# A fused sequence mixer and mixture-of-experts kernel: the pieces of a step placed anew in the five engines' queues

### Which function is being tuned?

```python
xz = x @ in_proj_w.T;  xc, z = split(xz)            # 256 + 256 channels
u  = causal_conv(xc, conv_w, 4 taps) + conv_b
dt = clip(sigmoid(u @ dt_w.T + dt_b), 1e-4, 1)
A  = -exp(A_log);  Bm = u @ B_w.T;  Cm = u @ C_w.T    # 16 states
# for each token:
state = exp(clip(dt * A, -5, 5)) * state + dt * B * u + 1e-6
y     = sum(state * C) + D * u
out   = (y * silu(z)) @ out_w.T
# experts, on the normalised x + out
shared = (silu(xt @ sg_w.T) * (xt @ su_w.T)) @ sd_w.T
w      = top-2 of sigmoid(xt @ router_w.T + bias), normalised
routed = sum_e w[:, e] * ((silu(xt @ wg[e].T) * (xt @ wu[e].T)) @ wd[e].T)
x + shared + routed
```

### Which lines change?

Each table holds the same names as often as before, in another order. Nothing else of the file differs. Below are the tables of the steady step and those of the end for three engines; the tables of the first step and the other two of the end are reordered in the same way.

```diff
 PE_SLOTS = (
-    "h U N yb0 G i0 U i1 h", "N G i0 X G i1 U G U", "yb1 U i0 N h G X xnT h", "i1 u0 i0 N X v0 N i1 op",
-    "i0 h X i1 N u1 G N i0", "X h i1 U U v1 h i0 X", "xn2T G i1 dt0 X f0 h U i0", "dt1 N f1 i1 h logit i0 G N",
-    "X i1 U U i0 X bc N i1", "h G h X i0 G i1 z0 G", "U N N G i0 z1 U cT i1", "U N i0 X G X h rank N",
-    "i1 h X wT0 U i0 wT1 i1 N", "G h G U i0 i1 N h X", "G U X X i0 h i1")
+    "G h U N G i0 i1 N X", "h yb0 G i0 i1 yb1 N G X", "h U U U U i0 N U xnT", "h G i1 u0 i0 v0 X i1 N",
+    "op N i0 X X h i1 u1 X", "h i0 G i1 v1 h U i0 i1", "xn2T G h dt0 f0 X N N i0", "i1 U dt1 f1 h logit i0 X i1",
+    "G U bc i0 X G X N N", "i1 z0 N h i0 G h i1 G", "i0 z1 U X U U N cT G", "U G i1 i0 h X X N rank",
+    "N i1 X wT0 h X i0 U wT1", "i1 G N h G U N i0 i1", "h G X U i0 i1 h")
 DVE_SLOTS = (
-    "C stats1 Q s0 s1 t0 t1 P s0 s1", "Q Q t0 t1 yd0 Q s0 t0 Q s1", "P yd1 P t1 P s0 t0 P s1 t1",
-    "s0 t0 C s1 t1 C x1 C C Q", "s0 t0 s1 C Q stats2 C P t1 s0", "s1 C t0 t1 s0 C t0 P s1 t1",
-    "s0 P t0 s1 t1 lg s0 r t0 s1", "C Q r P r t1 Q s0 Q r", "t0 r s1 Q r C P t1 r s0", "P r r t0 r s1 r t1 s0 r",
-    "P C t0 r C s1 r P r t1", "r s0 r r Q r r r t0 r", "P s1 r t1 Q r s0 r C r", "s1 t0 t1 C P r Q s0 s1 r",
-    "t0 t1 P C r Q Q")
+    "stats1 Q C s0 s1 t0 t1 P s0 s1", "P Q t0 t1 C yd0 C s0 s1 Q", "t0 Q yd1 C P t1 s0 C t0 s1",
+    "P t1 P s0 t0 s1 t1 x1 s0 s1", "C t0 Q C Q P C t1 stats2 C", "s0 s1 t0 t1 P s0 Q s1 t0 t1",
+    "s0 s1 t0 t1 P lg r s0 r t0", "r s1 P r t1 r C Q Q s0", "r t0 r s1 r t1 r P s0 Q", "r t0 C P r s1 s0 r C t1",
+    "r t0 P r P r s1 r s0 r", "r t1 r P r C r t0 Q r", "s1 r t1 r C s0 r s1 r t0", "Q r Q Q P Q C Q t1 C",
+    "s0 r s1 t0 t1 P r")
 ACT_SLOTS = (
-    "V d V e0 e1 d", "x V x X xnT d", "x d X E V E", "x E E X u0 E", "d x X x V V", "x X u1 X x xn2T",
-    "V X dt0 dt1 E d", "d sig d E V X", "E x x E E x", "X V d bc V d", "x z0 V X E z1", "X cT E V d d", "x V X d V E",
-    "E wT0 E wT1 d X", "d X V x x x", "V E d X X")
+    "e0 V d x x e1", "V V d E V x", "xnT d E x u0 X", "X d E E E X", "X d X d V x", "d x d x d E", "X E d V u1 X",
+    "x E E xn2T V dt0", "dt1 sig X V d x", "bc x x X V x", "V z0 X V E V", "E z1 X d E cT", "x X d E E X",
+    "wT0 X x V wT1 V", "d V d X d E", "x E x V X")
 POOL_SLOTS = (
-    "C c c c d", "d ln1 S c S", "gate0 c gate1 d d", "d S S C C", "c d C c d", "ln2 S c d C", "S clip0 S c d",
-    "C C S c d", "c C S clip1 S", "S c d S C", "C d C c S", "S d C C w0", "C w1 d c C", "c c C d S", "S d")
+    "c d C c d", "d ln1 S C c", "S c gate0 c C", "c gate1 d d c", "C S S d d", "ln2 C S c S", "c S S S d",
+    "d c S c C", "C C d S d", "clip0 C C clip1 c", "C d d w0 c", "d S w1 c S", "S c c C C", "C d S d C", "C S")
 SP_SLOTS = (
-    "W c c O W O", "W Y W W T c", "c T W Y W O", "c Y c O T Y", "T T c Y c c", "O xl W T Y O", "c T Y Y T Y",
-    "T W c O c T", "W W O Y T Y", "W cs c T T O", "O T O Y c Y", "W W O O Y Y", "W c W Y T T", "O O O c")
+    "O O c W c c", "T W Y W W c", "W W T Y c O", "T Y O c W W", "c c T Y T T", "Y Y O Y c T", "Y c W c T T",
+    "Y T c O c T", "xl W W W T O", "O cs Y Y O W", "O O W T c O", "Y O T O Y W", "W c O Y T c", "Y O Y T")
...
 PE_LAST = (
-    "N U h X yb0", "yb1 G G X N", "X U op G N", "U U xn2T G N", "X N logit G U", "X N rank X U", "G U X G N",
-    "X X N G U", "N G U N U", "G X U X X", "N N G G U", "N U X X N", "X G U N G", "X U G G N", "U")
+    "G h X U yb0", "G N N U G", "U U yb1 N op", "N X U xn2T X", "G logit X N N", "G X rank U N", "G X X U X",
+    "G X U G N", "U G U N X", "N G U N G", "N X U X G", "U N X G X", "N U X G N", "G U U X G", "N")
 DVE_LAST = (
-    "yd0 C Q yd1 Q C", "s0 P x1 Q stats2 P", "P C P Q C lg", "s1 r r r r r", "r C r r r Q", "r Q r r r C",
-    "r Q r r r r", "r r C P C r", "r Q r r r P", "Q r r C Q r", "r P P C P P", "P C Q Q Q C", "Q P C P P Q",
-    "P P C Q C C")
+    "C P Q Q yd0 yd1", "P C s0 x1 P s1", "C stats2 P Q lg Q", "r r r C r r", "r r P Q r C", "Q r r r r Q",
+    "Q C C r r r", "r r r P C r", "r r C r r r", "Q r r Q r P", "r P r C P Q", "P C P Q C P", "C P Q C P Q",
+    "Q C P Q C P")
 ACT_LAST = (
-    "e0 Y V X e1", "E X E V V", "E xn2T X E X", "E X Y Y E", "V sig V Y X", "V E Y E V", "Y X Y Y V", "X V X E E",
-    "X Y Y E V", "X V V E X", "X Y E Y Y", "X E V Y V", "E X V Y E", "Y X V")
+    "X X e0 E Y", "e1 V V E V", "E xn2T sig X V", "Y Y E Y X", "Y V E E X", "X V X V E", "V V Y Y X", "E X E Y X",
+    "E Y V Y E", "V X X V X", "Y E Y X E", "Y E X V Y", "X V E V Y", "E V Y")
...
```

More of the change, by code:

```diff
@@ L87 @@
 SP_SLOTS = (
-    "W c c O W O", "W Y W W T c", "c T W Y W O", "c Y c O T Y", "T T c Y c c", "O xl W T Y O", "c T Y Y T Y",
-    "T W c O c T", "W W O Y T Y", "W cs c T T O", "O T O Y c Y", "W W O O Y Y", "W c W Y T T", "O O O c")
+    "O O c W c c", "T W Y W W c", "W W T Y c O", "T Y O c W W", "c c T Y T T", "Y Y O Y c T", "Y c W c T T",
+    "Y T c O c T", "xl W W W T O", "O cs Y Y O W", "O O W T c O", "Y O T O Y W", "W c O Y T c", "Y O Y T")
 PE_FIRST = (
[4 rows of a table removed]
[4 rows of a table added]
 DVE_FIRST = (
[4 rows of a table removed]
[4 rows of a table added]
 ACT_FIRST = (
-    "x x xnT x u0 u1 d dt0", "d x x E X dt1 x d", "bc x d x x x x d", "V x cT wT0 d x d X", "d d E d V d E wT1",
@@ L103 @@
-    "d X d V x X E V", "x E X V X E V E", "x V V E d X E V", "d V X V X V X X", "V z0 V E E E X V", "E E E X X d X E",
-    "V z1 X")
[3 rows of a table added]
 POOL_FIRST = (
-    "clip0 S d w0 d", "c d d S d", "c d d c S", "c clip1 d S c", "c S w1 S S", "c d c c S", "S d S S c", "c c c S d",
-    "c S c c S", "d d d S S", "d d")
+    "d c S d S", "S d clip0 d S", "d w0 c S c", "c clip1 c S c", "c d d c w1", "d d d d S", "d S S S c", "S c d d S",
+    "S c c c S", "S c d c c", "S d")
 SP_FIRST = (
-    "W Y O T T c T", "cs W W T Y Y O", "c W W W O O W", "Y c xl Y Y W c", "Y c T W O Y c", "T T c W T W W",
@@ L110 @@
-    "W O Y O T c c", "O c W Y c c T", "T O W c Y T c", "c O O Y O Y T", "O O O c Y T O", "T W Y Y T")
+    "Y Y W xl T c T", "Y Y W T W W cs", "W W T W O c O", "Y W c O T c c", "W Y T O O c c", "c c O c T W W",
+    "c Y c O O W T", "O T O W T O T", "Y c Y O T O c", "O T c Y W T Y", "T Y O Y W Y Y", "O W T Y c")
 PE_LAST = (
-    "N U h X yb0", "yb1 G G X N", "X U op G N", "U U xn2T G N", "X N logit G U", "X N rank X U", "G U X G N",
-    "X X N G U", "N G U N U", "G X U X X", "N N G G U", "N U X X N", "X G U N G", "X U G G N", "U")
+    "G h X U yb0", "G N N U G", "U U yb1 N op", "N X U xn2T X", "G logit X N N", "G X rank U N", "G X X U X",
@@ L118 @@
+    "Q C P Q C P")
 ACT_LAST = (
-    "e0 Y V X e1", "E X E V V", "E xn2T X E X", "E X Y Y E", "V sig V Y X", "V E Y E V", "Y X Y Y V", "X V X E E",
-    "X Y Y E V", "X V V E X", "X Y E Y Y", "X E V Y V", "E X V Y E", "Y X V")
+    "X X e0 E Y", "e1 V V E V", "E xn2T sig X V", "Y Y E Y X", "Y V E E X", "X V X V E", "V V Y Y X", "E X E Y X",
+    "E Y V Y E", "V X X V X", "Y E Y X E", "Y E X V Y", "X V E V Y", "E V Y")
 POOL_LAST = (
-    "C C S", "gate0 gate1 S", "C ln2 S", "C S C", "C S S", "C S C", "C C C", "C S S", "C S S", "C S C", "C S S",
+    "S gate0 C", "C S C", "gate1 C ln2", "S S C", "S C C", "S S C", "S C C", "S C S", "S C C", "S S S", "C C C",
@@ L123 @@
     "S S")
 SP_LAST = (
-    "O T O", "T W W", "T W T", "T O W", "W W O", "O O O", "W T O", "O T W", "T T T", "T O O", "O W O", "W O O",
-    "T T W", "T W W", "W T O", "W W T")
+    "W O O", "T O W", "T T W", "T O O", "W T W", "W O O", "T T T", "W O T", "W W T", "O O T", "W O T", "T T O",
+    "O W T", "W O T", "W O W", "O W W")
 MISC_STAGE = {"xnT": 1, "u0": 1, "u1": 1, "dt0": 1, "dt1": 1, "bc": 1, "z0": 1, "z1": 1,
```

### What does the profiler show before the change?

The page is one execution under the profiler, slowest core; times in us unless marked ns, Lnnn a source line. Parts: engine busy times, 40 slices in busy tenths (PEclk is TensorE's granted clock), DMA queues, the critical chain, the costliest instruction groups (busy, mean ns, idle before and its releaser), DMA issues.

```text
span 1333.1 us, 26551 instructions
## 1 busy us (share of the span) xinstructions
PE 1196.3 (90%) x8725; PEld 1024.6 (77%) x8725; DVE 1133.8 (85%) x1788; ACT 899.9 (68%) x1435; POOL 846.9 (64%) x1370
## 2 busy tenths in 40 slices
PE   6878889799989999999999999999999998888773
PEld 3656767578887888888888888788888987888663
DVE  0899988989898989999898989999999989984232
ACT  4766655658777877779686868778786878653311
POOL 3454453864558874878668874888578875756434
PEclk9899988989999999999999999999999999999887
DMA  6322121235543666356544556255544656666663
GB/s 193 91 73 66 63 67 54 88 109 181 165 156 92 201 194 185 103 169 189 174 130 139 177 184 198 87 187 173 182 121 153 198 159 187 190 208 213 209 206 85
DMA packets 149594, 199.90 MB, mean 150 GB/s; under 512 B 14288, under 2 KB 87888, under 8 KB 149456
## 3 DMA queue, kind: packets, MB, share of 16 engines
q1 hardware_dynamic: 136368, 178.96, 43.4%
q0 software_dynamic: 8192, 16.79, 4.2%
q10 hardware_dynamic: 4896, 2.43, 0.6%
HBM read 169.48 MB, written 28.64 MB: 149 GB/s over the span
## 4 chain that ended last, share of the span: by engine, by line
PE 59%; DVE 19%; issue 8%; ACT 7%; POOL 4%; DMA 2%; POOLq 0%; DVEq 0%; SPq 0%; ACTq 0%
PE p_db L1037 11%; DVE p_db L1284 11%; PE p_y L1053 10%; PE p_misc L1062 8%; PE p_dn L1223 6%; PE p_gu L1211 5%; DVE h L1295 4%; PE p_gu L1202 4%; PE p_misc L1099 2%; PE p_misc L1117 2%; PE p_misc L1073 2%; ACT dA L881 2%; POOL ysel L802 1%; PE p_misc L1152 1%; PE p_misc L1143 1%
## 5 line engine op out<-in xcount | busy, mean ns | idle before, releaser
L1284 DVE TENSOR_TENSOR_SCAN p_db<-dA,p_db 128x512 f32<-128x512 f32 x512 | 617.8, 1218 | 81.3 <-PE p_db L1037 78.6
L755 POOL TENSOR_SCALAR dBT<-wT,bcT 128x256 f32<-128x256 f32 x704 | 337.0, 479 | 254.2 <-ACT wT L916 127.5
L1037 PE MATMUL p_db<-ident,dBT 128*128 128x128 f32 x2048 | 312.5, 278 | 70.8 <-DVE h L1295 61.2
L881 ACT ACTIVATE dA<-dt_sb,A_sb 128x510 f32<-128x510 f32 x512 | 332.8, 711 | 46.8 <-DVE p_db L1284 45.5
L1295 DVE TENSOR_TENSOR h<-p_db,c_wide 128x512 f32<-128x512 f32 x512 | 342.9, 682 | 7.1
L1037 PEld LDWEIGHTS p_db<-ident,dBT 128*128 128x128 f32 x2048 | 238.4, 143 | 124.6 <-issue 98.1
L1053 PE MATMUL p_y<-ident,h 128*128 128x128 f32 x2048 | 270.6, 278 | 0.1
L1053 PEld LDWEIGHTS p_y<-ident,h 128*128 128x128 f32 x2048 | 239.6, 144 | 16.7 <-issue 15.9
L942 ACT ACTIVATE dBT<-wT,eps,bcT 128x256 f32<-128x256 f32 x320 | 165.2, 591 | 0.0
L788 POOL DMA_INDIRECT xs_dram<-xn,slot x128 | 127.0, 993 | 57.6 <-issue 35.2
L802 POOL DMA_INDIRECT ysel<-ys_dram,slot x128 | 123.8, 967 | 62.4 <-issue 33.9
(11 more groups left out here) (211 smaller groups left out, 1476.4 us busy)
## 6 DMA issues: line engine op xcount, KB each, us to landing
c_wide<-rows_dram SPq DMA_DIRECT2D x256, 256.0 KB, 4.3
wring<-w_moe_dram SPq DMA_DIRECT2D x169, 384.0 KB, 4.2
xt<-xs_dram SPq DMA_DIRECT2D x41, 256.0 KB, 4.9
ys_dram<-yo SPq DMA_DIRECT2D x34, 256.0 KB, 2.4
dA<-w_moe_dram SPq DMA_DIRECT2D x12, 384.0 KB, 4.2
x_sb<-x_dram SPq DMA_DIRECT2D x16, 256.0 KB, 4.1
out_dram<-x SPq DMA_DIRECT2D x15, 256.0 KB, 2.5
xs_dram<-ysel SPq DMA_DIRECT2D x4, 512.0 KB, 6.0
```

The costliest lines, as they stand in the source:

```text
L755: op = pool.tensor_scalar(dBT[:, j % DBT_RING, c], wT[:, g % 2, c], bcT[:, g % 2, 0, c, n:n + 1], STATE_EPS, ALU.mult, ALU.add)
L881: act.activation(dst[:, :, 1:], src[:, :, 1:], ACT.Exp, scale=A_sb[:, half, n:n + 1]).then_inc(exp_done, 1)
L1037: mm = pe.transpose(p_db[half][:, c * P:(c + 1) * P], dBT[:, j % DBT_RING, c, half * P:(half + 1) * P], ident[:])
L1284: dve.tensor_tensor_scan(p_db[half][:], dA[:, j % DA_RING, half], p_db[half][:], 0.0, ALU.mult, ALU.add).then_inc(scan_done, 1)
```

### How long did it take before?

| | |
|---|---|
| median of 3 runs | 1336.18 us (1332.47 to 1336.85) |
| the profiled execution's own time | 1334.87 us |
| its span | 1333.1 us |
| TensorE matmul (PE) busy | 1196.3 us, 90% |
| VectorE (DVE) busy | 1133.8 us, 85% |
| ScalarE (ACT) busy | 899.9 us, 68% |
| GpSimd (POOL) busy | 846.9 us, 64% |
| chain that ended last | PE 59%, DVE 19%, issue 8%, ACT 7%, POOL 4%, DMA 2% |

### What happened to the run time?

The kernel now needs 1.5% less time.

The changed kernel takes 1313.95 us (median of 4 runs, 1312.72 to 1315.99) against 1334.33 us (4 runs, 1330.34 to 1336.85) for the kernel before. The ratio of after to before is 0.9852, with a 95% interval from 0.9820 to 0.9883: 20.4 us less. The profiled execution took 1312.89 us, with a span of 1311.2 us against 1333.1 us.

A forecast was written before the change was run, and what follows sets the result against it. The prediction took VectorE as the bound in the steady stretch. From 1336 us it took 13 us for shorter steady waits and added 4 us for the end, giving 1327 us, with 1303 to 1346 us as range.

The forecast's parts named there:

- VectorE is the bound: Steady stretch: VectorE, busy 151.46 of 160 us, sets the pace, since TensorE's 154.97 us includes pipeline latency.
- No work changes, so only waits can move; a quarter of VectorE's 40.8 us of waits for the transposes goes: Steady stretch: work, banks and buffers stay the same; shorter waits for transposes filling p_db save 10 us in 800.
- The place that the prediction read: TensorE's steady queue at 643.77 to 645.54: state sum and eight up-projection matmuls precede the transposes; the scan idles 1.87 us.
- The long distance between i0 and i1 is covered by routing operations set between scans and multiplies: Steady step: z1, cT and expert pieces separate i0 from i1, but routing operations in VectorE's queue give TensorE time.
- The start gives nothing, the other stretches perhaps 3 us: The start gives nothing, as most names there are empty; the other steady stretches save perhaps 3 us.
- The end costs 4 us because of pieces between yb0 and yb1: First step after the last group: several expert pieces between yb0 and yb1, already awaited 8.8 us, add 4 us.
- The prediction's way to a slower kernel: Last group's chain through yb1, normalisation, routing and scatter 8.0 us late, steady waits only change places: 1344 us; slower 0.29.

### Why the prediction held, and where it was off

The forecast was 1327 us, in a range from 1303 to 1346 us; the kernel took 1313.95 us against 1334.33 us. Direction and range were right, but the gain was 20.4 us where 9 us had been forecast, and it came mostly from something that the prediction did not have. That the direction came out was in good part luck: the waits that it was built on did not fall in the steady stretch.

The main cause is the spacing inside VectorE's queue. The new order puts fewer instructions straight behind the one whose result they need. In groups 4 to 13, whose steps repeat, neighbours with a small positive gap fell from 18.0 to 9.5 a group, and each costs about 0.12 us against neighbours that overlap. That gave 1.16 us a group, and 18.4 us over the whole trace, where shorter instructions gave 3.3 us and the waits 0.4 us. With some multiplies put back straight behind their scans (7.5 more a group), and nothing else changed, the kernel took 1330.9 us, 17 us more, at waits of 3.96 us a group against 3.98.

- "VectorE is the bound": right as far as it was tried. It was judged by its busy time, 151.46 of 160 us, and dependent neighbours added to its queue lengthened a group by about what they cost, with no wait getting shorter for it. But it does not bind alone: its waits for TensorE stayed, and the chain that ended last after the change went through TensorE for 61% of the span and through VectorE for 22%. No run took work from TensorE.
- "No work changes, so only waits can move; a quarter of VectorE's 40.8 us of waits for the transposes goes": this is the step that failed. The waits of VectorE in the repeating groups did not fall but grew, from 3.60 to 3.98 us a group. The wait for the transposes fell from 40.8 to 27.9 us, by more than the quarter, but logits, residual and routing began to wait instead, 13.2 us together. What shrank was the time between instructions that do not wait (1.16 us) and the length of instructions that are held up by another engine (0.38 us), neither of which the prediction counted.
- The place that the prediction read (a piece of expert work in front of two transposes, with 1.87 us of idleness behind) was a real wait, but not a loss by itself. With that 1.06 us piece put back in front of the transposes in the changed kernel, the scan's wait grew from 1.27 to 2.15 us, the next wait of 0.8 to 0.9 us vanished, and the kernel took 1313.2 us, no more.
- "The long distance between i0 and i1 is covered by routing operations set between scans and multiplies": no scan waited behind that long distance, but not for this reason. In the steps without routing, where no such operation stands there, none waited either. The routing operations did matter otherwise: one between a scan and its multiply makes both neighbours independent.
- "The start gives nothing, the other stretches perhaps 3 us": too small. The tables of the first step gave nothing, indeed (1336.7 us with them alone, ratio 0.9996). But the steady tables took 9.6 us from groups 0 to 3. Of these 4.6 us are spacing and 4.6 us fewer waits. Between 50 and 300 us the granted clock of TensorE was 0.97 instead of 0.95: it stood at the lower of its two levels for 13.7 us, against 27.3 us before. How much of the 4.6 us of waits the clock gave was not separated.
- "The end costs 4 us because of pieces between yb0 and yb1": the size was right, 3.6 us behind the last scan, the reason mostly wrong. With the tables of the end put back the stretch was 127.1 instead of 128.0 us, against 124.4 us before. With the steady tables alone changed it was 127.0 us, and with those of GpSimd and of the DMA queue left as before on top of that, 121.1 us. So it is the steady order of these two queues, or of one of them, that lengthened the end.

The prediction's way to a slower kernel held that the steady waits only change places. They did; the kernel was faster all the same.

The orders are fitted to one another. VectorE's new table alone took 1359.6 us against 1334.8 us of the kernel before, with waits of 5.84 us a group. GpSimd's alone took 1353.5 us. Those of TensorE, VectorE and ScalarE together took 1309.9 us. TensorE's and ScalarE's were not tried without VectorE's, so that they give nothing by themselves is not shown. Setting some routing operations back by up to two scans took 1342.0 us, though it removed the collision with GpSimd; moving one of them forward by one place took 1311.4 us.

### What carries over to other kernels?

When an engine is near full, do not look at its waits only: add up its lengths, overlaps, small gaps and waits over one repeating step, and see which neighbours depend on each other. Setting an independent instruction between a producer and its consumer on VectorE was worth about 0.12 us each time, in a queue that was nearly full and with the queue that feeds it reordered too. Done in VectorE's queue alone it made this kernel slower. A single wait taken away is worth nothing if the same supplier makes the next instruction wait; try it by moving that one piece, and compare the sum of the waits.

### What did the runs show of the hardware?

Where no other engine holds it up, an instruction of VectorE that needs nothing of its neighbour starts 0.08 to 0.10 us before the neighbour's recorded end; one that waits for it starts 0.03 us after. The Trainium skill (VectorE: DVE Perf Modes, section "The DRAIN you can't avoid") says that a semaphore on each of eight copies cost nothing extra. The trace agrees for setting one: the scans and multiplies here each set one too, and overlap all the same where they are independent. Waiting for the one that the neighbour sets is what costs the 0.12 us.

VectorE operations of 128x64 elements with two SBUF inputs took 1.10 to 1.25 us instead of 0.21 us when GpSimd's product of two SBUF tensors (1.27 us) ran beside them, about until that product was over. Scans and multiplies, which have one input in PSUM, kept their 1.22 and 0.69 us beside such products. The Trainium skill (GPSIMD Engine Reference, section "1. Specifications") says that GpSimd shares its SBUF interfaces with VectorE, with contention for instructions with two SBUF inputs. The trace agrees, and it shows the price here: up to nearly a whole operation of GpSimd, 1.0 us, for one of VectorE that takes 0.21 us by itself.
